# A fused early-fusion block: head maxima in 32-row float32 products, another embedding order, another split of the side work

### What does this kernel compute?

```python
h = patches(x) @ tok_W + tok_b            # (64, 36, 192); patches of 768 numbers
h = concatenate([h, txt], axis=1)         # (64, 68, 192)

def softmax_kernel(data, proj, is_query): # 12 heads of 16, proj (64, 16)
    dash = einsum('bhsd,md->bhsm', 16 ** -0.25 * data, proj)
    diag = 0.5 * 16 ** -0.5 * sum(data * data, axis=-1, keepdims=True)
    stab = max(dash, axis=-1 if is_query else (-2, -1), keepdims=True)
    return 64 ** -0.5 * (exp(dash - diag - stab) + 1e-4)

x = layernorm(h)
q, k, v = (split_heads(x @ W) for W in (Wq, Wk, Wv))
qp, kp = softmax_kernel(q, proj, True), softmax_kernel(k, proj, False)
d_inv = 1 / einsum('bhsm,bhm->bhs', qp, sum(kp, axis=2))
h = h + merge(einsum('bhsm,bhmd,bhs->bhsd', qp, einsum('bhsm,bhsd->bhmd', kp, v), d_inv)) @ Wo
h = h + gelu(layernorm(h) @ in_weight.T + in_bias) @ out_weight
```

### What was edited?

The head products (`dash`) are now made per tile of 91 tokens as twelve float32 matmuls over 32 rows each, from an unsplit copy of queries and keys (`qk`), the result in four banks; `maxima` takes two banks per instruction, six instructions per group. The split of queries and keys, needed for the stacks, moves to GpSimd (`split_qk`), the second group's behind the first group's bounds. The low parts of the feed-forward weights move from GpSimd to VectorE, behind the first group's queries, and their high parts on ScalarE between the key exponentials. The left patches travel with the token weights in the first array, and all three embeddings come ahead of the first transposes, with the bias added by a matmul of ones and the tokens copied out of PSUM by ScalarE; the statistics are taken from PSUM. The weights arrive as two arrays, that of queries and keys before the second images. Filler matmuls are fewer, and the order of heads, slots and banks changes with all this.

```diff
-                sp.wait_ge(qk_hi_ready[g], CHUNKS)
+                sp.wait_ge(qk_split[g], 1)
                 place(qk_hi, 0, keys, stacked_k)
                 place(qk_hi, 2, keys, stacked_k)
-                sp.wait_ge(qk_lo_ready[g], CHUNKS)
+                sp.wait_ge(qk_split[g], 2)
                 place(qk_lo, 1, keys, stacked_k)
                 place(qk_hi, 0, queries, stacked_q)
...
             for k in range(PARTS):
-                sp.dma_start(front[:, k], front_x[:, k]).then_inc(front_in[k], 16)
-            sp.dma_start(rest[:], rest_x).then_inc(rest_in, 16)
+                sp.dma_start(front[:, k * PART_COLS:(k + 1) * PART_COLS], front_x[k]).then_inc(front_in[k], 16)
+            sp.dma_start(h[:, TEXT_SLOT[0]:TEXT_SLOT[1] + 1], txt).then_inc(txt_in, 16)
+            sp.dma_start(w_raw[:, 0], w_qk).then_inc(w_in[0], 16)
             sp.dma_start(second[:], x_second).then_inc(x1_in, 16)
-            sp.dma_start(w0_raw, w_all[0:P, :]).then_inc(w0_in, 16)
-            sp.dma_start(w1_raw[0:REST], w_all[P:DIM, :]).then_inc(w1_in, 16)
-            sp.dma_start(w1_raw[REST:P], w_all[P:DIM, :]).then_inc(w1_in, 16)
-            sp.dma_start(up0_raw, w1_t[0:P, :]).then_inc(up_raw_in, 16)
-            sp.dma_start(up1_raw[0:REST], w1_t[P:DIM, :]).then_inc(up_raw_in, 16)
-            sp.dma_start(up1_raw[REST:P], w1_t[P:DIM, :]).then_inc(up_raw_in, 16)
-            sp.wait_ge(sel_made, 3)
+            sp.dma_start(w_raw[:, 1], w_vo).then_inc(w_in[1], 16)
+            sp.dma_start(up_raw[:], w1_t).then_inc(up_raw_in, 16)
...
-            def split_ffn_lo(n, half):
-                rows, value, hi, lo = FFN_PARTS[n]
-                cols = FFN_HALVES[half]
-                pool.wait_ge(ffn_hi, 2 * n + half + 1)
-                nc.gpsimd.tensor_tensor(lo[0:rows, cols], value[0:rows, cols], hi[0:rows, cols].bitcast(F32),
-                                        ALU.subtract).then_inc(ffn_weights, 1)
+            def split_qk(g):
+                whole, hi = qk[g][:], qk_hi[g]
+                pool.wait_ge(qk_ready[g], CHUNKS)
+                chained(qk_split[g], nc.gpsimd.tensor_copy(hi, whole))
+                nc.gpsimd.tensor_tensor(qk_lo[g], whole, hi.bitcast(F32), ALU.subtract).then_inc(qk_split[g], 1)
+            for g in range(GROUPS):
...
             root(0)
             root(1)
             root(2)
-            root(3)
+            clear(0)
             split_w(0, W_PARTS[1])
             split_w(1, W_PARTS[1])
-            clear(0)
-            clear(1)
...
             split_w(0, W_PARTS[2])
             split_w(1, W_PARTS[2])
-            for n in range(2):
-                for half in range(2):
-                    split_ffn_lo(n, half)
-            for g in range(GROUPS):
-                nc.gpsimd.memset(context[g][:], 0.0).then_inc(const_pool, 1)
+            split_qk(0)
+            clear(1)
+            pool.wait_ge(nb_ready[0], 1)
+            split_qk(1)
             for g in range(GROUPS):
                 eps_last(g)
...
-            def qk_parts(g, c):
-                bank = banks[:, QK_BANKS[g][c], 0:GT]
+            def copy_qk(g, c):
                 act.wait_ge(qk_mm[g], c + 1)
-                nc.scalar.activation(qk_hi[g][:, c], bank, ACT.Copy).then_inc(qk_hi_ready[g], 1)
-                nc.scalar.activation(qk_sq[g][:, c], bank, ACT.Square).then_inc(qk_sq_ready[g], 1)
...
+            def copy_tokens(t):
+                slot = EMBEDDED[t]
+                rows = ROWS[slot]
+                act.wait_ge(stats, len(TEXT_SLOT) + t + 1)
+                nc.scalar.activation(h[0:rows, slot], banks[0:rows, EMBED_BANKS[t], 0:DIM], ACT.Copy).then_inc(h_ready[t], 1)
+            def split_w_hi(part):
+                for n, hi in enumerate((w0_hi, w1_hi)):
+                    nc.scalar.activation(hi[:, part], raw_of(n, part), ACT.Copy).then_inc(w_hi, 1)
...
+            act.wait_ge(w_in[0], 16)
+            split_w_hi(W_PARTS[0])
+            act.wait_ge(w_in[1], 16)
+            split_w_hi(W_PARTS[1])
             transposed_hi(0, 0, xt, *XT_BANKS[0])
-            split_w_hi(w0_raw, w0_hi, slice(W_PARTS[1].start, W_PARTS[2].stop))
-            split_w_hi(w1_raw, w1_hi, slice(W_PARTS[1].start, W_PARTS[2].stop))
-            for c in range(CHUNKS):
-                qk_parts(0, c)
-            act.wait_ge(const_pool, 3 + CLEARED)
+            copy_qk(0, 0)
+            copy_qk(0, 1)
...
             for c in range(CHUNKS):
-                qk_parts(1, c)
-            act.wait_ge(const_pool, 3 + 2 * CLEARED)
+                copy_qk(1, c)
+            square_qk(1)
+            copy_diag(0)
+            act.wait_ge(const_pool, 5 + 2 * CLEARED)
             copy_values(1, 2)
-            act.wait_ge(up_raw_in, 16 * 3)
-            split_ffn(0)
             copy_values(1, 0)
             copy_values(1, 1)
-            copy_diag(0)
-            split_ffn(1)
             copy_diag(1)
             exp_k(0, 0)
             exp_k(0, 1)
+            act.wait_ge(up_raw_in, 16)
+            split_ffn(0)
             exp_k(0, 2)
+            split_ffn(1)
...
                 dve.wait_ge(emb_mm[t], 1)
-                nc.vector.tensor_tensor(h[0:rows, slot], banks[0:rows, t, 0:DIM], bias[0:rows], ALU.add
-                                        ).then_inc(h_ready[t], 1)
-                dve.wait_ge(h_ready[t], 1)
-                row_stats(0, slot, h)
+                nc.vector.bn_stats(bn_st[0][0:rows, slot], banks[0:rows, EMBED_BANKS[t], 0:DIM]).then_inc(stats, 1)
...
+            def maxima(g, t, s):
+                rows = KEY_ROWS[t]
+                if s == 0:
+                    dve.wait_ge(dash_mm[g], t + 1)
                 nc.vector.tensor_reduce(
-                    bounds[g][0:rows, t].rearrange("p (s h) -> p s h", s=2)[:, :, heads],
-                    banks[0:rows, dash_bank(g, n)].rearrange("p (s h m) -> p s h m", s=2, m=FEAT),
+                    bounds[g][0:rows, t, s * QUAD:s * QUAD + HEADS].rearrange("p (a h) -> p a h", a=2),
+                    banks[0:rows, 2 * s:2 * s + 2, 0:3 * P].rearrange("p a (h m) -> p a h m", m=FEAT),
                     AX_X, ALU.max).then_inc(maxed[g], 1)
...
                 nc.vector.memset(lo[REST:P].bitcast(F32), 0.0).then_inc(cleared, 1)
-            split_proj()
+            for sel in (sel_q, sel_k):
+                nc.vector.memset(sel[:].bitcast(F32), 0.0).then_inc(sel_cleared, 1)
+            scale_proj()
             dve.wait_ge(cleared, 4)
...
-            dve.wait_ge(rest_in, 16)
             embedded(0)
             take_moments(1)
-            norm(0, h)
             embedded(1)
             take_moments(2)
+            norm(0, h, TEXT_SLOT[0:1])
+            dve.wait_ge(h_ready[0], 1)
             norm(1, h)
+            dve.wait_ge(h_ready[1], 1)
             norm(2, h)
-            split_qk_lo(P, w0_raw, w0_hi, w0_lo, 1, w0_ready)
-            split_qk_lo(REST, w1_raw, w1_hi, w1_lo, 2, w1_ready)
+            split_qk_lo(0, P, w0_hi, w0_lo, w0_ready)
+            split_qk_lo(1, REST, w1_hi, w1_lo, w1_ready)
             transposed_lo(0, 0, xt, *XT_BANKS[0])
             embedded(2)
             take_moments(3)
+            norm(0, h, TEXT_SLOT[1:2])
+            dve.wait_ge(h_ready[2], 1)
             norm(3, h)
-            for c in range(CHUNKS):
-                qk_rest(0, c)
-            dve.wait_ge(const_pool, 3 + CLEARED)
-            for n in range(2):
-                maxima(0, n)
+            dve.wait_ge(const_pool, 5 + CLEARED)
+            maxima(0, 0, 0)
+            maxima(0, 0, 1)
             transposed_lo(0, 1, xt, *XT_BANKS[1])
-            for n in range(2, 5):
-                maxima(0, n)
-            for c in range(CHUNKS):
-                qk_rest(1, c)
-                maxima(0, 5 + c)
-            maxima(0, 8)
-            dve.wait_ge(const_pool, 3 + 2 * CLEARED)
-            maxima(1, 0)
+            maxima(0, 1, 0)
+            maxima(0, 1, 1)
+            maxima(0, 2, 0)
+            maxima(0, 2, 1)
             bound_of(0)
-            for n in range(1, 6):
-                maxima(1, n)
+            dve.wait_ge(const_pool, 5 + 2 * CLEARED)
+            maxima(1, 0, 0)
+            maxima(1, 0, 1)
             eps_k(0, 0)
-            for n in range(6, 9):
-                maxima(1, n)
+            maxima(1, 1, 0)
+            maxima(1, 1, 1)
             eps_k(0, 1)
+            maxima(1, 2, 0)
+            maxima(1, 2, 1)
             bound_of(1)
             for p in range(PAIRS):
                 eps_q(0, p)
+            for n in range(2):
+                for half in range(2):
+                    split_ffn_lo(n, half)
...
+                return front[:, at:at + P]
+            def warm_up(n, bank):
                 for _ in range(n):
-                    nc.tensor.matmul(banks[:, 7, 0:2 * P], warm[:, 0:P], warm, start=True, stop=True)
-            def embed(t):
-                slot = EMBEDDED[t]
-                if t > 0:
...
-                    if t == 0 and c % PART_C == 0:
```

(224 more changed lines are left out.)

149 lines of the change are left out of this document (69 added, 80 removed).

### What does the profiler show before the change?

How to read it: one execution, slowest core, us unless ns; L and a number is a source line. 1 busy time by engine, 2 the same in 40 slices (tenths; PEclk the granted TensorE clock), 3 DMA queues, 4 the chain that set the end, 5 groups by cost and what they waited for, 6 DMA issues and landing times.

```text
span 91.5 us, 1836 instructions; the slowest of 8 cores (90.9 to 91.5 us)
## 1 busy us (share of the span) xinstructions
PE 84.4 (92%) x711; PEld 72.5 (79%) x711; DVE 52.0 (57%) x129; ACT 35.6 (39%) x91; POOL 25.0 (27%) x68
## 2 busy tenths in 40 slices
PE   4999799877999999999999999989899999999980
PEld 4999679667679766556879899886899997999960
DVE  4394476854578942999969725368484364600040
ACT  1300002880286159113444780626729224362200
POOL 5997063069800008950030002002100021000000
PEclk9999999999999999999999999999999999999999
DMA  1999999934765367600000000000000000020002
GB/s 30 296 193 282 277 287 236 220 103 110 172 143 137 84 154 170 143 0 7 0 0 0 7 4 0 7 0 0 0 0 0 7 0 0 0 86 0 0 0 102
DMA packets 3736, 7.46 MB, mean 81 GB/s; under 512 B 992, under 2 KB 1680, under 8 KB 3728
## 3 DMA queue, kind: packets, MB, share of 16 engines
q1 hardware_dynamic: 3312, 7.12, 30.5%
q10 hardware_dynamic: 416, 0.23, 1.0%
HBM read 4.02 MB, written 0.43 MB: 49 GB/s over the span
## 4 chain that ended last, share of the span: by engine, by line
PE 60%; DMA 12%; DVE 11%; ACT 6%; SPq 4%; issue 2%; POOL 1%; DVEq 0%; ACTq 0%
DMA raw<-w_all 12%; PE banks L1013 10%; PE banks L999 9%; PE banks L942 7%; PE banks L929 5%; PE banks L870 4%; PE banks L872 3%; PE banks L871 3%; PE banks L963 3%; PE banks L854 3%; PE banks L899 3%; DVE nb L645 3%; PE banks L912 2%; PE banks L820 2%; ACT v L450 2%
## 5 line engine op out<-in xcount | busy, mean ns | idle before, releaser
L626 DVE TENSOR_REDUCE bounds<-banks 91x8 f32<-91x512 f32 (+1 forms) x18 | 11.5, 679 | 3.8 <-PE banks L872 3.7
L680 DVE TENSOR_TENSOR h<-banks,h 128x384 f32<-128x384 f32 (+2 forms) x7 | 2.9, 440 | 11.2 <-PE banks L1013 8.8
L999 PE MATMUL banks<-qk_hi,up_hi 128*128 128x256 f32 (+1 forms) x36 | 8.9, 320 | 0.0
L793 PE MATMUL banks<-qk_lo 128*128 128x256 f32 x40 | 7.7, 361 | 1.3 <-DVE qk_lo L702 1.3
L327 POOL TENSOR_TENSOR var_eps<-bn_mv,ln_eps 128x1 f32<-128x1 f32 (+2 forms) x6 | 1.4, 227 | 25.7 <-DVE bn_mv L577 25.6
L793 PEld LDWEIGHTS banks<-qk_lo 128*128 128x128 f32 x40 | 7.1, 262 | 1.3 <-DVE qk_lo L702 1.3
L870 PE MATMUL banks<-proj_hi,qk_hi 128*91 128x512 f32 (+1 forms) x18 | 7.3, 404 | 0.1
L872 PE MATMUL banks<-proj_hi,qk_lo 128*91 128x512 f32 (+1 forms) x18 | 7.1, 393 | 0.0
L871 PE MATMUL banks<-proj_lo,qk_hi 128*91 128x512 f32 (+1 forms) x18 | 7.1, 392 | 0.0
L942 PEld LDWEIGHTS banks<-context,qp 128*68 128x68 f32 x96 | 6.3, 142 | 0.9 <-issue 0.8
L942 PE MATMUL banks<-context,qp 128*68 128x34 f32 x96 | 6.3, 227 | 0.5 <-ACT context L473 0.5
(11 more groups left out here) (115 smaller groups left out, 190.8 us busy)
## 6 DMA issues: line engine op xcount, KB each, us to landing
stack<-qk_hi SPq DMA_DIRECT2D x16, 102.0 KB, 2.2
front<-front_x SPq DMA_DIRECT2D x3, 320.0 KB, 5.7
stack<-qk_lo SPq DMA_DIRECT2D x8, 102.0 KB, 2.2
w_sb<-w SPq DMA_DIRECT2D x1, 576.0 KB, 9.1
second<-x_second SPq DMA_DIRECT2D x1, 384.0 KB, 10.3
raw<-w_all SPq DMA_DIRECT2D x1, 384.0 KB, 11.4
raw<-w_all SPq DMA_DIRECT2D x2, 192.0 KB, 9.8
raw<-w_t SPq DMA_DIRECT2D x1, 384.0 KB, 7.8
```

The source lines that it names most:

```text
L626: nc.vector.tensor_reduce(bounds[g][0:rows, t].rearrange("p (s h) -> p s h", s=2)[:, :, heads], banks[0:rows, dash_bank(g, n)].rearrange(" ...
L793: nc.tensor.matmul(banks[:, 7, 0:2 * P], warm[:, 0:P], warm, start=True, stop=True)
L999: last = nc.tensor.matmul(banks[:, UP_BANKS[g][c % ahead], 0:FFN_TOKENS[g]], wt, x, start=(n == 0), stop=(n == 4))
```

### How fast was the old version?

| | |
|---|---|
| time, median of 3 runs | 94.03 us (93.93 to 94.1) |
| profiled execution | 93.47 us, its slowest core's span 91.5 us |
| spans of the 8 cores | 90.9 to 91.5 us, granted clock 0.999 to 1.0 |
| TensorE matmul busy | 84.4 us (92%) |
| VectorE busy | 52.0 us (57%) |
| ScalarE busy | 35.6 us (39%) |
| GpSimd busy | 25.0 us (27%) |
| TensorE's longest waits | 1.3 us for the first zeroed tile, 1.2 us for the value weights' low part |

### What did the forecast say?

From 21 us TensorE hardly waits, so its work and what feeds it up to the first group's last feature set the end. Terms -6.6 +3 -2.1 -1.5 +0.5 sum to -6.7 us: 87.3 us predicted, range 84 to 91.

### Faster or slower?

Change in run time: -10.0%.

The changed kernel took 84.8 us (84.46 to 85.06, 4 runs) against 94.06 us (93.93 to 95.64, 4 runs) before; the ratio is 0.8998, with a 95% interval of 0.8963 to 0.9034. That is 9.3 us less. Ratios compare only executions that no group of cores slowed down, so a ratio can differ a little from the quotient of the medians. Of the cores' spans, the median went from 91.05 to 82.25 us, 8.8 us less; the slowest core's, from which both traces are read, from 91.5 to 83.3 us (the profiled execution took 85.06 us).

The account below looks back on a forecast made before the run.

Parts of the forecast that it names:

- a saving of 6.6: Head products on TensorE: 144 overlapping instructions at 0.04 us, 5.8 us instead of 12.4, so 6.6 us saved.
- The waits between TensorE and VectorE: Head products and maxima: one tile fills all four banks, engines alternate, about 3 us of the saving returns as waits.
- the 0.95 us that the forecast gave them: Maxima on VectorE: 18 of 0.68 us become 12 of 768 elements at 0.95 us, 11.4 instead of 12.2 us.
- The conversion of the bounds: First group's bounds on VectorE: slowed by GpSimd's low parts; 0.3 us for both conversions once those go, gaining 2.1 us.
- The first stage: Before the values: query and key weights load earlier, but embeddings and bias precede the transposes; about 1.5 us gained.
- The end: From 46.22 us to the last matmul: work stays, about 0.5 us more of waits on the later stacks.
- The strongest counter-case: Head products: strips do not overlap, products take 15.7 us, 3.3 more, eating other gains: 95.5 us; chance of slower 0.06.

### Why was the prediction right in direction and range, and which of its steps missed?

**The main cause.** The head products (features of queries and keys by head, of which only the maxima are kept) became cheap on TensorE: 54 matmuls at 0.232 us, 12.5 us, became 144 instructions in 5.5 us, 7.0 us less on an engine that was 92% busy. They overlap because each contracts 32 rows and four of them stand on different strips of rows of the array. With the four strips made one, same instructions and same count, a tile of products took 2.82 instead of 0.91 us and the kernel 123.5 us. The kernel before, with its old products cut to one pass of three, the low parts of the feed-forward weights moved to VectorE and those of the value weights made earlier, came to 85.4 us: relief of TensorE in another form brings nearly the same gain. The forecast was 5.8 us for the products and a saving of 6.6, from the pace of the context matmuls, which use half the array's columns each and pace at 0.034 us, where the attention matmuls, which need more than half, pace at 0.061. This step held. The Trainium skill, "TensorE: Matmul & The Clock Gate", Part 3 on packing small matmuls, has 3.07 times for four row tiles of 512 columns; this case's 3.1 times, in float32 with 128 columns, agrees.

**The waits between TensorE and VectorE, forecast at 3 us, were the step that failed.** The forecast was that with one tile of products filling all four banks the two engines take turns, and that 3 us of the saving come back as waits. From the first value matmul to the first group's attention the kernel before took 31.8 us on the two cores on which the conversion below was short, and the kernel after 26.2 us on every core, 5.6 less, where the products alone gave 7.0. So waits and all else in that stretch took back 1.4 us. TensorE's idle time there rose by 0.9 us (from 0.19 to 1.13); the other 0.5 was not taken apart. Of its waits only some 0.4 us were for VectorE at the head products. A likely reason, not tested by itself, is that TensorE had other work in program order for nearly every pair of maxima (projections, squares, values, features). The maxima themselves took the 0.95 us that the forecast gave them.

**The conversion of the bounds, forecast at 2.1 us, was worth 0.77 us against the kernel before.** It fell from 2.42 to 0.29 us (the step that rounds the first group's bounds on VectorE, which GpSimd no longer runs beside). But in the kernel before TensorE was full behind it: the six cores with the slow conversion took 32.56 us for that stretch, the two on which it took 0.99 us took 31.8. With the low parts alone moved off GpSimd all eight cores ran like those two, and the kernel took 94.0 against 94.55 us (ratio 0.9899). Only part of it shows as a wait, 0.2 us; the rest is that VectorE reached the maxima behind it later, and the next head product needed their bank. With TensorE relieved by one pass of head products, it waited 2.0 us for the slow conversion, and shortening it gave 1.8 us of span, 85.85 to 84.05 us. The forecast read its place on the chain of waits as its price. It also blamed the low parts alone: on six cores the conversion ended some 0.15 us after GpSimd's memsets of the context that followed them (on core 6 at 40.31 us), and only on the other two right behind the low parts. The Trainium skill, "SBUF — State Buffer", section "SBUF: two separate sides", says that VectorE and GpSimd share a pair of ports under an exclusive lock. The trace agrees in kind, with 2.42 us beside a busy GpSimd and 0.29 beside an idle one.

**These two misses nearly cancelled, which is luck.** The forecast had +3 and -2.1, together 0.9 us back; the slowest core shows 32.56 us before and 26.20 after, 6.36 less for 7.0 of products, so 0.6 us back. The sum of the forecast was 6.7 us and the change 9.3. On the median core the 2.6 us between them are 0.4 from the products, 0.3 from waits and conversion together, 0.9 from the first stage, 0.5 from the end, and 0.5 between the spans and the measured time, which was not traced.

**The first stage, forecast at 1.5 us, gave 2.4, and partly for another reason.** The first value matmul came 2.4 us earlier on the median core (20.6 to 18.2 us) and 1.85 on the slowest. The forecast had it from the earlier load of the query and key weights. But the first transposes came only 0.3 us earlier on the median core and no earlier on the slowest, 15.72 against 15.61 us, as they now stand behind the second images (TensorE waits 2.3 us for them there). The largest part is a wait of 1.18 us at the first value matmul, for a low part that GpSimd made behind a root it had to wait for; with that order alone changed, the kernel gained about 1.0 us (93.49 against 94.55, ratio 0.9897). The rest of the stage was not taken apart.

**The end, forecast at 0.5 us of new waits, did not change:** from the attention to the last down-projection it took 34.58 us before (53.65 to 88.23) and 34.52 after (45.44 to 79.96). The late split of the second group's queries and keys on GpSimd added nothing there.

**The strongest counter-case, 95.5 us if the strips did not overlap,** did not happen, and it was priced too low. Its own terms, 3.3 us more for the products in place of 6.6 less, add up to 97.2 us. With the products in one strip the kernel took 123.5 us: they need 16.9 us at full clock where the forecast had 15.7, and the clock did not stay full, which no term had.

On the median span the measured stages close: 2.4 us in the first and 6.4 in the middle are the 8.8 us measured.

### What carries over to other kernels?

Where a contraction has only 32 rows, put four independent products on the four strips of rows: it was worth 3.1 times here, in plain float32, and made the split into high and low parts for them needless. The four also wrote four banks; whether they need to was not tested. Price a wait by what the bound engine does meanwhile, not by its place on the chain: the same 2.1 us were worth 0.8 us beside a full TensorE and 1.8 us beside a relieved one, so a faster main stage must be made together with the side work that feeds it. A wait printed beside one instruction can be less than its cost, as work queued behind it comes late too; compare start times with a run, or a core, that lacks it. When TensorE is relieved, look at its granted clock before the time is believed.

### What did the runs show of the hardware that was not expected?

With one pass of the head products in the kernel before, and so a new wait of 2.0 us for the conversion, TensorE's granted clock fell from 1.0 to 0.5 at its end or within 1 us behind it on cores 3 to 6, and stayed there some 44 us on core 4 and some 7 on core 3; cores 0, 2 and 7 had the same wait and kept it. The kernel took 107.7 us, though the cores that kept the clock spanned 85.3 to 86.7. With the wait taken away it took 86.6 us, with full clocks on all cores. That is a second use of moving the side work off GpSimd, worth more than its microseconds.

A VectorE conversion beside GpSimd ended behind one GpSimd instruction on two cores (0.99 us) and behind three in a row on the other six (2.42 us), though it started at the same point of GpSimd's work: at 37.88 us on core 4 and 37.89 on core 6, both beside a subtraction row that began at 36.54. What decided is open.

With the products all in one strip, the clock fell to 0.5 on core 6 although TensorE was busy for all of the 2 us windows around the fall. So the busy share of the profile does not tell by itself whether the clock will hold. Whether the narrow products were the reason, or the transposes and the weights' low parts behind them, was not taken apart.
